# The second FFN of a gated cross-attention block: eight tiles of 112 tokens, or seven of 128

## The chip, the cores and the metric

The kernel runs on one core of one Trainium2 chip. The metric is the device time of one execution in microseconds. Before the change it is 579.47 us (median of three runs, 579.12 to 579.60).

## What is computed

The input x has 8 sequences of 112 tokens with 256 features (896 tokens in all). Two layers follow, each a gated cross-attention against 375 context tokens and a gated FFN. The change touches only the last step, the FFN of the second layer. Its operands are rounded to an FP4 grid in blocks of 16 values:

```python
def fp4_linear(x, w):
    return jnp.einsum('bsk,nk->bsn', fp4_quant_dequant(x), fp4_quant_dequant(w))
gate = fp4_linear(x, w_gate)          # 256 -> 704 features
y = fp4_linear(x, w_up)
h = jax.nn.silu(gate) * y
return fp4_linear(h, w_down)          # 704 -> 256 features
...
x = x + jnp.tanh(g_ffn[1]) * _L1_ffn_ref(_layernorm(x, axis=-1), L1_ffn_w_gate, L1_ffn_w_up, L1_ffn_w_down)
```

Every token is computed by itself, so the 896 tokens can be cut into tiles anywhere.

## The kernel before, in words

All engines run hand-written instruction streams that meet only through semaphores. The tokens lie on the partitions: x is a tile of 112 partitions by 8 sequences by 256 features. The order of work in the attention is written out in the strings ORDER and DRAIN; DRAIN[1] is the last turn of the second attention and already holds the first pieces of the FFN: FZ transposes the first normalised and quantised tokens, FG0 to FG3 are the four matmul parts of gate and up for the first tile.

The second FFN runs tile by tile, a tile being one sequence of 112 tokens (NB is 8, SQ is 112). Per tile b:

- PE computes gate and up in four parts of 352 columns (`gate_and_up`, L1470; f_zT, the transposed tokens, is the stationary operand), transposes the next quantised tokens (`transpose_z`, L1454), then works on older tiles: `down(b - 2)` (L1710) and `transpose_h(b - 1)` (L1700).
- ACT applies silu (L825), copies the transposed tokens out of PSUM (`move_zT`, L679), takes absolute values (L835) and copies the transposed hidden values (L839, two copies per tile).
- DVE runs `hidden(b)`: product of silu and up (L1292), the block maxima (L1297), scales (L1298 to L1300), the division (L1301), the grid rounding (L1303, L1304, L1307) and half of the rescaling (L1310). In between stands `finish(b - 2)` (L1275), which multiplies the result of `down` by the gate and adds the token's residual x. Almost each of these steps waits for the one before it. After hidden(2) and hidden(3) DVE also normalises and quantises the last sequence (L1006 to L1024).
- POOL does the other half of the rescaling (L615).
- SP stores each finished tile with one DMA (L512).

Three rules order the streams: `down(m)` waits until `finish(m - 1)` has read PSUM bank 7; `gate_and_up` waits for silu and for L1292 of the tile before; the steps of `hidden` follow each other. After the last tile come `down(6)`, `transpose_h(7)`, `down(7)` on PE and `finish(6)`, `finish(7)` on DVE. Near the end of the attention SP loads parts of the queries with small SBUF-to-SBUF DMAs (L444), three for each sequence.

```python
            for b in range(NB):
                if b:
                    for part in range(4):
                        gate_and_up(b, part)
                if b + 1 < NB:
                    transpose_z(b + 1)
                if b >= 2:
                    down(b - 2)
                if b:
                    transpose_h(b - 1)
```

Of the kernel before, what the change touches and what calls it, by code (L numbers as in the profile page):

```python
# [18 lines left out]
ALU = mybir.AluOpType  # L19
ACT = mybir.ActivationFunctionType  # L20
# [26 lines left out]
INF = 1e30  # L47
Z_STEPS, H_STEPS = 10, 9
Z_PARTS = ((), (), (0, 1), (2, 3, 4), (5,), (6, 7), (8,), (9,))
ROUND_INT = 1.5 * 2.0 ** 23  # L50
# [24 lines left out]
)  # L75
# [13 lines left out]
BANK_OF = {"Q": (1,), "K": (0, 0), "V": (1, 0, 1), "X": (0, 1), "QX": (0,)}  # L89
OUT_BANK = 1  # L90


# [44 lines left out]
def build_program(nc, a, out):  # L137
    ctx = ExitStack()
    with ctx:
# [150 lines left out]
        at[0] = 0  # L290
        f_h = Fp4Tiles("hstep", H_STEPS, take, SQ, NF)
        f_zT = take(128, [HALF, SQ])
        f_sil = take(SQ, [NF])
        f_hq = take(SQ, [FP])
        f_hT = take(128, [FC, SQ])
        f_o = take(SQ, [NB, D])

# [29 lines left out]
        for l in range(2):  # L327
# [8 lines left out]
            for n in ("ctx_loaded", "rows_loaded"):  # L336
# [5 lines left out]
                                            "hstep", "habs_ready", "hqa_ready", "hqb_ready", "hT_mm", "hT_ready", "down_mm", "y_ready")}  # L342
        y_stored = sem("y_stored")

# [4 lines left out]
        def _(sp):  # L349
# [157 lines left out]
            for turn in range(NB):  # L507
                turn_transfers(1, turn)

            for b in range(NB):  # L510
                sp.wait_ge(g1["y_ready"], b + 1)
                sp.dma_start(out[:, bass.ds(b, 1), :], f_o[:, bass.ds(b, 1), :]).then_inc(y_stored, 16)  # L512
            sp.wait_ge(y_stored, 16 * NB)


        @block.gpsimd
        def _(pool):
# [91 lines left out]
            def rescale_h(b):  # L609

                pool.wait_ge(g1["hstep"], (b + 1) * H_STEPS)
                if b:
                    pool.wait_ge(g1["hT_mm"], b)
                half = f_h.wide[1] // 2
                pool.tensor_tensor(f_h.blocks(f_hq[:, 0:NF])[:, half:], f_h.blocks(f_h.grid)[:, half:],  # L615
                                   f_h.scale[:, half:].unsqueeze(2).to_broadcast([SQ, half, BLK]), ALU.mult
                                   ).then_inc(g1["hqb_ready"], 1)

            rescale_z(NB - 2)
            pool.wait_ge(g1["pad_ready"], 1)  # L620
            for b in range(NB):
                rescale_h(b)
                if b == 3:
                    rescale_z(NB - 1)
# [3 lines left out]
        def _(act):  # L628
# [101 lines left out]
            def attention(l):  # L730
# [14 lines left out]
                for turn in range(NB + 1):  # L745
                    for kind, k, n in turn_items(l, turn):
# [8 lines left out]
                        elif kind == "FZ":  # L755
                            move_zT(0)
                        elif kind == "T":
# [61 lines left out]
            load_functions(SILU_SET)  # L819
            for b in range(NB + 1):  # L820
                if b < NB:
                    act.wait_ge(g1["gate_mm"], b + 1)
                    if b:
                        act.wait_ge(g1["hstep"], (b - 1) * H_STEPS + 1)
                    act.activation(f_sil.rearrange("p (a n) -> p a n", a=2), psum[0:SQ, 0:2, 0:NF // 2], ACT.Silu  # L825
                                   ).then_inc(g1["sil_ready"], 1)
# [6 lines left out]
                if b < NB:  # L833
                    act.wait_ge(g1["hstep"], b * H_STEPS + 6)
                    act.activation(f_h.const, f_h.norm, ACT.Abs).then_inc(g1["habs_ready"], 1)  # L835
                if b:
                    act.wait_ge(g1["hT_mm"], b)
                    for k, n in ((0, 4), (4, 2)):
                        act.activation(f_hT[:, k:k + n, :], banks[4 + k // 4][:, 0:n * SQ].rearrange("p (f n) -> p f n", f=n), ACT.Copy  # L839
                                       ).then_inc(g1["hT_ready"], 1)  # L840
# [3 lines left out]
        def _(dve):  # L844
# [427 lines left out]
            def finish(m):  # L1272

                dve.wait_ge(g1["down_mm"], m + 1)
                dve.scalar_tensor_tensor(f_o[:, m, :], banks[7][0:SQ, 0:D], gates[0:SQ, 3:4], x[:, m, :], ALU.mult, ALU.add  # L1275
                                         ).then_inc(g1["y_ready"], 1)

            def hidden(b):
# [11 lines left out]
                dve.wait_ge(g1["sil_ready"], b + 1)  # L1290
                up = psum[0:SQ, 2:7:4, 0:NF // 2] if b == 0 else psum[0:SQ, 2:4, 0:NF // 2]
                step_of(dve.tensor_tensor(q.src.rearrange("p (a n) -> p a n", a=2), up,  # L1292
# [12 lines left out]
                if b >= 2:  # L1305
# [4 lines left out]
                dve.tensor_tensor(q.blocks(f_hq[:, 0:NF])[:, 0:half], q.blocks(q.grid)[:, 0:half],  # L1310
                                  q.scale[:, 0:half].unsqueeze(2).to_broadcast([SQ, half, BLK]), ALU.mult
                                  ).then_inc(g1["hqa_ready"], 1)
# [12 lines left out]
            finish(NB - 2)  # L1325
            finish(NB - 1)


        @block.tensor
        def _(pe):  # L1330
# [126 lines left out]
            def gate_and_up(b, part):  # L1457

                w, c = divmod(part, 2)
                if part == 0:  # L1460
                    pe.wait_ge(g1["zT_ready"], b + 1)
                    if b:
                        pe.wait_ge(g1["sil_ready"], b)
                    else:
                        pe.wait_ge(attn[1]["nmax_ready"], NB * H)
                elif part == 2 and b:
                    pe.wait_ge(g1["hstep"], (b - 1) * H_STEPS + 1)
                bank = banks[6] if b == 0 and part == 3 else banks[part]
                for kk in range(HALF):
                    last = pe.matmul(bank[0:SQ, 0:NF // 2], f_zT[:, kk, :], wT1[w][:, kk * FP + c * (NF // 2):kk * FP + (c + 1) * (NF // 2)],  # L1470
                                     start=kk == 0, stop=kk == HALF - 1)
                if c:
                    last.then_inc(g1["up_mm" if w else "gate_mm"], 1)

            def attention(l):
# [109 lines left out]
                for turn in range(NB + 1):  # L1585
                    for kind, k, n in turn_items(l, turn):
# [19 lines left out]
                        elif kind == "FZ":  # L1606
                            transpose_z(0)
                        elif kind == "FG":
# [86 lines left out]
            def transpose_h(m):  # L1695

                pe.wait_ge(g1["hqa_ready"], m + 1)
                pe.wait_ge(g1["hqb_ready"], m + 1)
                for f in range(FC):
                    last = pe.transpose(banks[4 + f // 4][:, (f % 4) * SQ:(f % 4 + 1) * SQ], f_hq[:, f * 128:f * 128 + 128],  # L1700
                                        ident[0:SQ, 0:SQ])
                last.then_inc(g1["hT_mm"], 1)

            def down(m):
# [4 lines left out]
                for f in range(FC):  # L1709
                    last = pe.matmul(banks[7][0:SQ, 0:D], f_hT[:, f, :], wT1[2][:, f * D:(f + 1) * D], start=f == 0, stop=f == FC - 1)  # L1710
                last.then_inc(g1["down_mm"], 1)

            for b in range(NB):
# [12 lines left out]


# [93 lines left out]
```

## Time and profile before

| | |
|---|---|
| median of the runs | 579.47 us |
| time of the profiled execution | 575.78 us |
| its span, first to last instruction | 574.0 us |
| PE busy | 476.6 us (83%) |
| DVE busy | 392.4 us (68%) |
| ACT busy | 255.1 us (44%) |
| POOL busy | 132.8 us (23%) |
| mean granted TensorE clock | 0.922 of full |

The shares are means over stages that differ. The second FFN is the last 84 us or so of the span. A line of a timeline gives start, duration, engine, source line, operation, and in brackets how long the engine had been idle and what released it. Records of one line that follow each other are merged (x12 means twelve). A matmul with fp32 operands leaves two records.

### The profile page before, as it was taken

To read this page: it belongs to the slowest core of one execution; us is meant where nothing else is said; L and a number is where in the kernel's file an instruction comes from. 1 tells how busy PE (TensorE), PEld (TensorE's weight loads), DVE (VectorE), ACT (ScalarE), POOL (GpSimd) and SP (SyncE) were. 2 spreads that over 40 slices of the span, in tenths; PEclk is the share of its full clock that TensorE was granted. 3 is DMA by queue.
4 is the path that set the end of the run, shared out by engine and by line. 5 is a ranking of instruction groups with operands and counts; after the bars stand their busy time and mean duration, and the time that the engine had idled before them with its cause. 6 is when DMAs were issued, how large, how long until landed. Compare 5 with 4: busy or idle time off the path is not lost.

```text
span 574.0 us, 10785 instructions
## 1 busy us (share of the span) xinstructions
PE 476.6 (83%) x4003; PEld 322.5 (56%) x4003; DVE 392.4 (68%) x1214; ACT 255.1 (44%) x566; POOL 132.8 (23%) x147
## 2 busy tenths in 40 slices
PE   5667549999999979967655899999999989898986
PEld 2444327667666646733443566666676566565664
DVE  4366538788698576388995557685685784488882
ACT  3423207658558534524641255365464445351320
POOL 2202002353753651501101112122122100011110
PEclk8787659999999997987997799999999999999997
DMA  4877866466355380140006463653643600000000
GB/s 113 189 145 275 250 115 144 106 134 148 98 113 130 81 177 33 36 94 15 27 13 118 130 134 99 141 126 94 131 107 67 134 2 2 1 0 18 9 17 25
DMA packets 42343, 54.37 MB, mean 95 GB/s; under 512 B 19068, under 2 KB 35260, under 8 KB 40718
## 3 DMA queue, kind: packets, MB, share of 16 engines
q1 hardware_dynamic: 42018, 53.15, 39.9%
q8 instruction: 32, 0.52, 0.4%
q10 hardware_dynamic: 272, 0.52, 0.3%
q14 instruction: 21, 0.17, 0.1%
HBM read 40.53 MB, written 12.95 MB: 93 GB/s over the span
## 4 chain that ended last, share of the span: by engine, by line
DVE 27%; PE 27%; issue 14%; ACT 3%; DMA 1%; POOL 1%; SPq 0%; DVEq 0%; ACTq 0%; POOLq 0%
PE psum L1424 4%; PE psum L1510 3%; PE psum L1523 3%; PE psum L1492 3%; DVE arena L1068 2%; PE psum L1556 2%; PE psum L1441 2%; PE psum L1402 2%; PE psum L1352 2%; PE psum L1710 1%; DVE arena L1304 1%; DVE arena L1301 1%; DVE arena L1297 1%; DVE arena L1292 1%; ACT arena L835 1%
## 5 line engine op out<-in xcount | busy, mean ns | idle before, releaser
L1492 PE MATMUL psum<-arena 99*112 99x375 bf16 (+1 forms) x256 | 86.5, 356 | 35.6 <-issue 18.7
L760 ACT ACTIVATE arena<-psum 125x448 f32<-125x448 f32 x192 | 94.2, 543 | 47.4 <-PE psum L1510 45.6
L1064 DVE TENSOR_REDUCE arena<-psum 112x1 f32<-112x375 f32 x128 | 66.1, 543 | 31.5 <-PE psum L1492 28.8
L1068 DVE CUSTOM_DVE_ANT_0 arena<-psum,maskqk 112x375 bf16<-112x375 f32 x128 | 68.3, 545 | 19.0 <-issue 17.6
L532 POOL TENSOR_TENSOR arena<-arena 128x750 f32<-128x750 f32 (+1 forms) x32 | 34.0, 1063 | 197.8 <-ACT arena L724 197.8
L1510 PEld LDWEIGHTS psum<-arena 102*125 102x125 bf16 x768 | 66.9, 140 | 14.0 <-ACT arena L760 3.8
L1510 PE MATMUL psum<-arena 102*125 102x112 bf16 x768 | 71.1, 224 | 2.0 <-ACT arena L760 2.0
L1492 PEld LDWEIGHTS psum<-arena 99*112 99x112 bf16 (+1 forms) x256 | 33.6, 134 | 63.5 <-issue 47.7
L1523 PE MATMUL psum<-arena 125*32 125x112 f32 x1536 | 57.8, 269 | 0.0
L1424 PE MATMUL psum<-arena,w_k 128*128 128x375 f32 x128 | 53.3, 545 | 1.0 <-DVE arena L995 1.0
L1441 PE MATMUL psum<-w_v,arena 128*125 128x256 f32 x192 | 53.0, 402 | 1.1 <-ACT arena L715 1.1
L715 ACT ACTIVATE arena<-psum 125x256 f32<-125x256 f32 x48 | 18.3, 382 | 70.0 <-PE psum L1441 70.0
L1441 PEld LDWEIGHTS psum<-w_v,arena 128*125 128x125 f32 x192 | 36.9, 200 | 12.5 <-issue 4.5
L1523 PEld LDWEIGHTS psum<-arena 125*32 125x32 f32 x1536 | 34.2, 110 | 15.7 <-issue 12.7
L995 DVE SCALAR_TENSOR_TENSOR arena<-psum,b_k,arena 128x375 f32<-128x375 f32 x32 | 19.4, 607 | 33.3 <-PE psum L1424 30.4
L537 POOL TENSOR_TENSOR arena<-arena 128x750 bf16<-128x750 f32 (+1 forms) x32 | 34.1, 1065 | 32.2 <-ACT arena L728 32.2
L1470 PE MATMUL psum<-wT,arena 128*112 128x352 f32 x128 | 39.6, 460 | 0.4 <-ACT arena L679 0.4
L1352 PE MATMUL psum<-identb 128*128 128x512 bf16 x117 | 35.7, 406 | 3.3 <-POOL identb L526 3.3
L1506 PE MATMUL psum<-identb,maskqk 112*125 112x448 bf16 x96 | 35.5, 369 | 1.1 <-DMA arena<-arena 0.6
L728 ACT ACTIVATE arena<-arena 128x750 bf16<-128x750 f32 (+1 forms) x32 | 19.5, 611 | 33.7 <-POOL arena L532 33.7
L1424 PEld LDWEIGHTS psum<-arena,w_k 128*128 128x128 f32 x128 | 26.2, 219 | 14.4 <-issue 4.6
L1710 PE MATMUL psum<-wT,arena 128*112 128x256 f32 x96 | 26.4, 434 | 7.2 <-DVE arena L1275 6.3
(201 smaller groups left out, 745.2 us busy)
## 6 DMA issues: line engine op xcount, KB each, us to landing
k_scr<-arena SPq DMA_DIRECT2D x48, 187.5 KB, 2.8
arena<-k_scr SPq DMA_DIRECT2D x16, 562.5 KB, 6.5
arena<-k_scr SPq DMA_DIRECT2D x16, 375.0 KB, 7.8
arena<-in_ctx_n SPq DMA_DIRECT2D x8, 375.0 KB
arena<-k_scr SPq DMA_DIRECT2D x16, 187.5 KB, 9.0
arena<-in_ctx_T SPq DMA_DIRECT2D x8, 375.0 KB, 3.4
q_scr<-arena SPq DMA_DIRECT2D x48, 56.0 KB, 2.7
arena<-q_scr SPq DMA_DIRECT2D x16, 168.0 KB, 3.1
```

The source lines that it names most:

```text
L537: pool.tensor_tensor(parts[:, 2], rest, parts[:, 1], ALU.subtract).then_inc(s[low], 1)
L760: act.activation(pr[k % NP], t_bank[k % 2][0:KP, 0:GROUP * SQ], ACT.Exp).then_inc(s["p_ready"], 1)
L1064: dve.tensor_reduce(nmax[:, k:k + 1], s_bank[at_bank][0:SQ, 0:SK], AX.X, ALU.max, negate=True).then_inc(s["nmax_ready"], 1)
L1068: dve.tensor_tensor_reduce(masked[at_bank], s_bank[at_bank][0:SQ, 0:SK], maskqk[:, :], 1.0, -2 * INF, ALU.add, ALU.max, accum_out=nmax[:, ...
L1352: pe.matmul(bank, identb[:, 0, :], identb[:, :, :], start=True, stop=True)
L1424: last = pe.matmul(bank[:, 0:SK], w_k[l][:, kk, k * 128:k * 128 + 128], ctxT[:, kk, :], start=kk == 0, stop=kk == HALF - 1)
L1441: last = pe.matmul(bank[0:KP, 0:D], ctxT[:, kk, k * KP:(k + 1) * KP], w_v[l][:, kk, :], start=kk == 0, stop=kk == HALF - 1)
L1470: last = pe.matmul(bank[0:SQ, 0:NF // 2], f_zT[:, kk, :], wT1[w][:, kk * FP + c * (NF // 2):kk * FP + (c + 1) * (NF // 2)], start=kk == 0, ...
L1492: pe.matmul(s_bank[at % NS][0:SQ, 0:SK], qx[i][0:rows, k, :], kx[i][0:rows, k, :], start=True, stop=True).then_inc(s["s_mm"], 1)
L1506: pe.matmul(t_bank[k % 2][0:KP, 0:GROUP * SQ], maskqk[:, c * KP:(c + 1) * KP], identb[0:SQ, :, 0:SQ], start=True, stop=False, skip_group_c ...
L1510: last = pe.matmul(t_bank[k % 2][0:KP, j * SQ:(j + 1) * SQ], kx[i][0:ROWS_T, h, c * KP:(c + 1) * KP], qx[i][0:ROWS_T, h, :], start=not l, ...
L1523: last = pe.matmul(pv_bank[32 * j:32 * j + 32, g * SQ:(g + 1) * SQ], vx[i][:, c, GROUP * g + j, :], pr[k % NP][:, j * SQ:(j + 1) * SQ], st ...
```

## The change

The hidden part of the second FFN is cut into NT = 7 tiles of TOK = 128 tokens. The tokens are still normalised, quantised and transposed per sequence of 112, but f_zT now keeps all 896 of them side by side, and a tile takes 128 columns of it. A tile thus needs the transposes of two sequences, so one more (FZ1) is done in the last turn of the attention and the loop runs one ahead (b + 2). The residual x is needed in rows of 128 as well: SP copies x into a new tile f_x with 14 DMAs (a sequence that spans two tiles goes in two pieces), 13 of them as soon as sequences 0 to 6 are done and the last when sequence 7 is. finish reads f_x and waits for these copies. The outputs go from tiles of 128 to the layout of 112 with 14 DMAs in place of 8.

```diff
@@ -46,6 +46,8 @@
+TOK = 128
+NT = NB * SQ // TOK
@@ -71,7 +73,7 @@
-    "T0 Z0 T1 T2 ZR T3 PV0 Z1 Z2 PV1 T4 T5 PV2 Z3 Z4 PV3 T6 T7 PV4 Z5 Z6 PV5 T8 T9 PV6 Z7 PV7 T10 T11 PV8 PV9 FZ PV10 PV11 E D FG0 FG1 G FG2 OUT FG3",
+    "T0 Z0 T1 T2 ZR T3 PV0 Z1 Z2 PV1 T4 T5 PV2 Z3 Z4 PV3 T6 T7 PV4 Z5 Z6 PV5 T8 T9 PV6 Z7 PV7 T10 T11 PV8 PV9 FZ0 PV10 PV11 E FZ1 D FG0 FG1 G FG2 OUT FG3",
@@ -88,6 +90,9 @@
+MOVES = [b + 1 + sum((n + 1) * SQ > m * TOK > n * SQ for n in range(b + 1) for m in range(1, NT)) for b in range(NB)]
@@ -288,12 +293,13 @@
-        f_h = Fp4Tiles("hstep", H_STEPS, take, SQ, NF)
-        f_zT = take(128, [HALF, SQ])
...
-        f_hT = take(128, [FC, SQ])
-        f_o = take(SQ, [NB, D])
+        f_h = Fp4Tiles("hstep", H_STEPS, take, TOK, NF)
+        f_zT = take(128, [HALF, NB * SQ])
...
+        f_hT = take(128, [FC, TOK])
+        f_x = take(TOK, [NT, D])
+        f_o = take(TOK, [NT, D])
@@ -507,10 +513,28 @@
+            def pieces(n, size, other):
+                at, left = n * size, size
+                while left:
+                    rows = min(left, other - at % other)
+                    yield at // other, at % other, at - n * size, rows
+                    at, left = at + rows, left - rows
+
+            sp.wait_ge(attn[1]["pv_mm"], (NB - 1) * STEPS)
             for b in range(NB):
-                sp.wait_ge(g1["y_ready"], b + 1)
-                sp.dma_start(out[:, bass.ds(b, 1), :], f_o[:, bass.ds(b, 1), :]).then_inc(y_stored, 16)
-            sp.wait_ge(y_stored, 16 * NB)
+                sp.wait_ge(attn[1]["x_done"], b + 1)
+                if b == NB - 1:
+                    sp.wait_ge(rows_moved, 16 * MOVES[NB - 2])
+                for t, row, q, rows in pieces(b, SQ, TOK):
+                    sp.dma_start(f_x[row:row + rows, t, :], x[q:q + rows, b, :]).then_inc(rows_moved, 16)
+            sp.wait_ge(rows_moved, 16 * MOVES[NB - 1])
+            for t in range(NT):
+                sp.wait_ge(g1["y_ready"], t + 1)
+                for b, q, row, rows in pieces(t, TOK, SQ):
+                    sp.dma_start(out[q:q + rows, b, :], f_o[row:row + rows, t, :]).then_inc(rows_moved, 16)
+            sp.wait_ge(rows_moved, 16 * 2 * MOVES[NB - 1])
@@ -613,12 +637,12 @@
-            for b in range(NB):
+            for b in range(NT):
                 rescale_h(b)
@@ -676,7 +700,7 @@
-                act.activation(f_zT, banks[6][:, 0:HALF * SQ].rearrange("p (f n) -> p f n", f=HALF), ACT.Copy
+                act.activation(f_zT[:, :, m * SQ:(m + 1) * SQ], banks[6][:, 0:HALF * SQ].rearrange("p (f n) -> p f n", f=HALF), ACT.Copy
@@ -817,26 +841,26 @@
-            for b in range(NB + 1):
-                if b < NB:
+            for b in range(NT + 1):
+                if b < NT:
...
-                if b + 1 < NB:
-                    move_zT(b + 1)
+                if b + 2 < NB:
+                    move_zT(b + 2)
@@ -1272,7 +1296,8 @@
                 dve.wait_ge(g1["down_mm"], m + 1)
-                dve.scalar_tensor_tensor(f_o[:, m, :], banks[7][0:SQ, 0:D], gates[0:SQ, 3:4], x[:, m, :], ALU.mult, ALU.add
+                dve.wait_ge(rows_moved, 16 * MOVES[NB - 1 if m == NT - 1 else NB - 2])
+                dve.scalar_tensor_tensor(f_o[:, m, :], banks[7][0:TOK, 0:D], gates[0:TOK, 3:4], f_x[:, m, :], ALU.mult, ALU.add
@@ -1448,8 +1473,10 @@
-                elif m == 1:
+                elif m == 2:
                     pe.wait_ge(g1["hstep"], 1)
+                else:
+                    pe.wait_ge(g1["zT_ready"], m)
@@ -1458,7 +1485,7 @@
                 if part == 0:
-                    pe.wait_ge(g1["zT_ready"], b + 1)
+                    pe.wait_ge(g1["zT_ready"], b + 2)
@@ -1467,7 +1494,7 @@
-                    last = pe.matmul(bank[0:SQ, 0:NF // 2], f_zT[:, kk, :], wT1[w][:, kk * FP + c * (NF // 2):kk * FP + (c + 1) * (NF // 2)],
+                    last = pe.matmul(bank[0:TOK, 0:NF // 2], f_zT[:, kk, b * TOK:(b + 1) * TOK], wT1[w][:, kk * FP + c * (NF // 2):kk * FP + (c + 1) * (NF // 2)],
@@ -1707,22 +1734,22 @@
-            for b in range(NB):
+            for b in range(NT):
...
-                if b + 1 < NB:
-                    transpose_z(b + 1)
+                if b + 2 < NB:
+                    transpose_z(b + 2)
...
-            down(NB - 2)
-            transpose_h(NB - 1)
-            down(NB - 1)
+            down(NT - 2)
+            transpose_h(NT - 1)
+            down(NT - 1)

```

## Rows read from the trace of the kernel before

**Rows 1.** The chain that ended last, two pieces: start us, us, what.

```profile
547.12 0.89 DVE arena L1292
548.03 0.90 DVE arena L1297
```

**Rows 2.** The timeline, tiles 5 to 7 of the second FFN.

```profile
533.25 4.90 PE L1470 MATMUL psum<-wT,arena 128*112 128x352 f32 x16
...
539.31 0.88 DVE L1292 TENSOR_TENSOR arena<-psum,arena 112x704 f32<-112x704 f32 x1
...
541.41 4.90 PE L1470 MATMUL psum<-wT,arena 128*112 128x352 f32 x16
...
547.12 0.88 DVE L1292 TENSOR_TENSOR arena<-psum,arena 112x704 f32<-112x704 f32 x1
...
549.51 4.90 PE L1470 MATMUL psum<-wT,arena 128*112 128x352 f32 x16
...
554.92 0.88 DVE L1292 TENSOR_TENSOR arena<-psum,arena 112x704 f32<-112x704 f32 x1
555.84 0.89 DVE L1297 TENSOR_REDUCE arena<-arena 112x44 f32<-112x704 f32 x1
```

**Rows 3.** Lines by form: the same DVE operation on 112 and on 128 partitions.

```profile
L1297 DVE TENSOR_REDUCE arena<-arena 112x44 f32<-112x704 f32 x8 | 7.1, 886 | 0.3
...
L1095 DVE TENSOR_REDUCE w_scale<-w 128x48 f32<-128x768 f32 x6 | 5.7, 942 | 0.0
```

**Rows 4.** Lines by form: PE weight loads of 128 and 112 columns, ACT copies.

```profile
L1424 PEld LDWEIGHTS psum<-arena,w_k 128*128 128x128 f32 x128 | 26.2, 219 | 14.4 <-issue 4.6 <-DVE arena L995 2.4
...
L1710 PEld LDWEIGHTS psum<-wT,arena 128*112 128x112 f32 x96 | 19.0, 204 | 12.5 <-issue 6.7 <-ACT arena L839 1.1
...
L839 ACT ACTIVATE arena<-psum 128x448 f32<-128x448 f32 x8 | 4.2, 528 | 7.4 <-PE psum L1700 7.4
...
L839 ACT ACTIVATE arena<-psum 128x224 f32<-128x224 f32 x8 | 2.8, 349 | 0.0
```

**Rows 5.** The timeline at the end of the kernel.

```profile
561.61 5.25 PE L1710 MATMUL psum<-wT,arena 128*112 128x256 f32 x12 [4.03 <-DVE arena L1275]
...
562.34 1.13 POOL L615 TENSOR_TENSOR arena<-arena 112x352 f32<-112x352 f32 x1 [6.69 <-DVE arena L1307]
...
566.69 0.74 PE L1700 MATMUL psum<-ident,arena 112*128 112x112 f32 x6
...
567.47 0.79 ACT L839 ACTIVATE arena<-psum 128x448 f32<-128x448 f32 x2 [7.41 <-PE psum L1700]
...
568.31 2.84 PE L1710 MATMUL psum<-wT,arena 128*112 128x256 f32 x12 [0.88 <-ACT arena L839]
571.19 0.48 DVE L1275 SCALAR_TENSOR_TENSOR arena<-psum,gates,x 112x256 f32<-112x256 f32 x1 [3.82 <-PE psum L1710]
```

**Rows 6.** Queues: issue (min/median/max ns) and landing of lines 444 and 512.

```profile
L444 SPq DMA_DIRECT2D arena<-arena x48: 502/589/1424, 70.9 to 476.3; - x48
...
DMA to landing us min/median/max: 1.6/3.0/8.1
...
L512 SPq DMA_DIRECT2D out<-arena x8: 317/317/328, 517.3 to 571.7; - x8
...
out<-arena SPq DMA_DIRECT2D x8, 112.0 KB, 1.9
```

**Rows 7.** The timeline, the first finish.

```profile
516.78 0.48 DVE L1275 SCALAR_TENSOR_TENSOR arena<-psum,gates,x 112x256 f32<-112x256 f32 x1
```

**Rows 8.** The timeline, where the second early transpose goes.

```profile
487.96 0.54 ACT L763 ACTIVATE arena<-psum 128x448 f32<-128x448 f32 x1 [0.19 <-PE psum L1523]
...
489.04 2.53 PE L1470 MATMUL psum<-wT,arena 128*112 128x352 f32 x8
```

**Rows 9.** Stretches: PE, PEld, DVE, ACT, POOL busy (count), granted clock, DMA, GB/s.

```profile
557.50:561.50 4.00, 0.07 (x1) 0.00 (x0) 2.97 (x6) 1.47 (x3) 0.00 (x0) 0.78 0.00 0
561.50:564.00 2.50, 2.39 (x6) 1.84 (x7) 1.29 (x2) 0.00 (x0) 1.13 (x1) 0.50 0.16 46
```

More of the change, by code:

```diff
@@ L290, in build_program @@
         at[0] = 0
-        f_h = Fp4Tiles("hstep", H_STEPS, take, SQ, NF)
-        f_zT = take(128, [HALF, SQ])
-        f_sil = take(SQ, [NF])
-        f_hq = take(SQ, [FP])
-        f_hT = take(128, [FC, SQ])
-        f_o = take(SQ, [NB, D])
+        f_h = Fp4Tiles("hstep", H_STEPS, take, TOK, NF)
+        f_zT = take(128, [HALF, NB * SQ])
+        f_sil = take(TOK, [NF])
+        f_hq = take(TOK, [FP])
+        f_hT = take(128, [FC, TOK])
+        f_x = take(TOK, [NT, D])
+        f_o = take(TOK, [NT, D])
         z_at = [0]
@@ L342, in build_program @@
                                             "hstep", "habs_ready", "hqa_ready", "hqb_ready", "hT_mm", "hT_ready", "down_mm", "y_ready")}
-        y_stored = sem("y_stored")
+        rows_moved = sem("rows_moved")
         block = ctx.enter_context(nc.Block())
@@ L615, in rescale_h @@
                 pool.tensor_tensor(f_h.blocks(f_hq[:, 0:NF])[:, half:], f_h.blocks(f_h.grid)[:, half:],
-                                   f_h.scale[:, half:].unsqueeze(2).to_broadcast([SQ, half, BLK]), ALU.mult
+                                   f_h.scale[:, half:].unsqueeze(2).to_broadcast([TOK, half, BLK]), ALU.mult
                                    ).then_inc(g1["hqb_ready"], 1)
@@ L755, in attention @@
                         elif kind == "FZ":
-                            move_zT(0)
+                            move_zT(k)
                         elif kind == "T":
@@ L824, in _ @@
                         act.wait_ge(g1["hstep"], (b - 1) * H_STEPS + 1)
-                    act.activation(f_sil.rearrange("p (a n) -> p a n", a=2), psum[0:SQ, 0:2, 0:NF // 2], ACT.Silu
+                    act.activation(f_sil.rearrange("p (a n) -> p a n", a=2), psum[0:TOK, 0:2, 0:NF // 2], ACT.Silu
                                    ).then_inc(g1["sil_ready"], 1)
-                if b + 1 < NB:
-                    move_zT(b + 1)
+                if b + 2 < NB:
+                    move_zT(b + 2)
                 if b == 1:
@@ L832, in _ @@
                     load_functions(SILU_SET)
-                if b < NB:
+                if b < NT:
                     act.wait_ge(g1["hstep"], b * H_STEPS + 6)
@@ L838, in _ @@
                     for k, n in ((0, 4), (4, 2)):
-                        act.activation(f_hT[:, k:k + n, :], banks[4 + k // 4][:, 0:n * SQ].rearrange("p (f n) -> p f n", f=n), ACT.Copy
+                        act.activation(f_hT[:, k:k + n, :], banks[4 + k // 4][:, 0:n * TOK].rearrange("p (f n) -> p f n", f=n), ACT.Copy
                                        ).then_inc(g1["hT_ready"], 1)
@@ L1290, in hidden @@
                 dve.wait_ge(g1["sil_ready"], b + 1)
-                up = psum[0:SQ, 2:7:4, 0:NF // 2] if b == 0 else psum[0:SQ, 2:4, 0:NF // 2]
+                up = psum[0:TOK, 2:7:4, 0:NF // 2] if b == 0 else psum[0:TOK, 2:4, 0:NF // 2]
                 step_of(dve.tensor_tensor(q.src.rearrange("p (a n) -> p a n", a=2), up,
@@ L1310, in hidden @@
                 dve.tensor_tensor(q.blocks(f_hq[:, 0:NF])[:, 0:half], q.blocks(q.grid)[:, 0:half],
-                                  q.scale[:, 0:half].unsqueeze(2).to_broadcast([SQ, half, BLK]), ALU.mult
+                                  q.scale[:, 0:half].unsqueeze(2).to_broadcast([TOK, half, BLK]), ALU.mult
                                   ).then_inc(g1["hqa_ready"], 1)
@@ L1324, in _ @@
                         output_tokens(NB - 1, part)
-            finish(NB - 2)
-            finish(NB - 1)
+            finish(NT - 2)
+            finish(NT - 1)
         @block.tensor
@@ L1606, in attention @@
                         elif kind == "FZ":
-                            transpose_z(0)
+                            transpose_z(k)
                         elif kind == "FG":
@@ L1699, in transpose_h @@
                 for f in range(FC):
-                    last = pe.transpose(banks[4 + f // 4][:, (f % 4) * SQ:(f % 4 + 1) * SQ], f_hq[:, f * 128:f * 128 + 128],
-                                        ident[0:SQ, 0:SQ])
+                    last = pe.transpose(banks[4 + f // 4][:, (f % 4) * TOK:(f % 4 + 1) * TOK], f_hq[:, f * 128:f * 128 + 128],
+                                        ident[:, :])
                 last.then_inc(g1["hT_mm"], 1)
@@ L1709, in down @@
                 for f in range(FC):
-                    last = pe.matmul(banks[7][0:SQ, 0:D], f_hT[:, f, :], wT1[2][:, f * D:(f + 1) * D], start=f == 0, stop=f == FC - 1)
+                    last = pe.matmul(banks[7][0:TOK, 0:D], f_hT[:, f, :], wT1[2][:, f * D:(f + 1) * D], start=f == 0, stop=f == FC - 1)
                 last.then_inc(g1["down_mm"], 1)
-            for b in range(NB):
+            for b in range(NT):
                 if b:
```

## The prediction, made before the change was run

> **What bounds the kernel now.** I read the chain of waits first. From the first tile of the second FFN to the last it runs through DVE, step after step of `hidden`, with ACT's absolute value between; [rows 1] are two links, a product and the maxima behind it. The timeline then gives the pace. L1292, which opens a tile on DVE, starts at 539.31, 547.12 and 554.92 [rows 2]: a tile costs DVE 7.81 us. PE is close behind: its gate and up parts for the same tiles end at 533.25 + 4.90 = 538.15, at 546.31 and at 554.41, that is 1.16, 0.81 and 0.51 us before DVE needs them [rows 2]. PE's period (541.41 to 549.51) is 8.10 us, longer than DVE's, and it holds out only because two earlier tiles, in which DVE also quantises sequence 7, let it get ahead. So DVE sets the end, with PE a fraction of a microsecond under it.
>
> **Part 1, one tile fewer.** DVE, ACT and POOL work along the free dimension, and 704 columns stay 704 columns; only the partitions go from 112 to 128. Is that free? L1297 reduces 112x704 in 886 ns and L1095 reduces 128x768 in 942 ns [rows 3]. The 64 extra columns at about 1 ns each explain the whole 56 ns, so 16 more partitions cost nothing. Were time proportional to tokens, the second would be 886 x 128/112 x 768/704 = 1,105 ns. So a tile of 128 costs DVE what a tile of 112 does, and the eighth, a plain one, goes: **-7.81 us**.
>
> **Part 2, PE per tile.** Gate and up stream 352 and `down` 256 columns as before; the token tile is the stationary side. Weight loads run beside matmuls: those of 112 columns take 204 ns in L1710, those of 128 columns 219 ns in L1424 [rows 4], while a matmul record of gate and up takes 4.90/16 = 306 ns [rows 2] and one of `down` 2.84/12 = 237 ns [rows 5]. Scaled by columns, 204 x 128/112 = 233 ns, still under 237. I take 0 between matmuls; the other bound, all the growth (29 ns on 28 loads) exposed, is 0.81 us a tile, below as a rival. The six `transpose_h` records stream 128 columns for 112: 0.74 x 16/112 = 0.1 us at most, 0.08 taken. In the loop this eats slack: before the last tile (now tile 6) PE has 0.81 - 2 x 0.08 = 0.65 us left, so it is hidden. At the end it is on the path once: **+0.08 us**.
>
> The Trainium skill ("TensorE: Matmul & The Clock Gate", section "LDWEIGHTS (loading the stationary operand)") says that a weight load's time goes with its columns and not with the contraction, which speaks against this change. The trace agrees in part: 7% more time for 14% more columns. By that rule with all loads exposed the sum would be the rival's, 1.6 us worse.
>
> **Part 3, ACT.** Silu and absolute value keep 704 columns. The two copies of L839 grow from 448 to 512 and from 224 to 256 columns; the slope is (528 - 349)/224 = 0.8 ns a column [rows 4], so 51 + 26 ns. In the loop ACT waits anyway; at the end, before the last `down`, **+0.08 us**.
>
> **Part 4, the copies of x.** SP issues 13 DMAs behind the last three query loads, which are on the path, and start no later than 476.3 [rows 6]. The copies come after them in the same queue, so they don't delay them; nothing critical stands behind them on SP. An issue costs SP 0.32 to 0.59 us [rows 6], so 13 are out by about 485. The fourteenth needs sequence 7, and only the last `finish` needs it. The first `finish` starts at 516.78 [rows 7], 30 us later; each copy (at most 112 KB) lands like an output, in 1.9 us, or like the small copies, in 3.0 and at worst 8.1 us [rows 6]. Cost 0, hidden by the first two tiles; without that cover it would be the slower rival. The added wait in `finish` stands on DVE before L1307. L1297 of a later tile already has three waits and starts 0.04 us after L1292 ends (554.92 + 0.88 to 555.84 [rows 2]), so a wait that is already met costs nothing; the other end is 0.05 us for each of seven.
>
> **Part 5, FZ1.** PE's second transpose falls where PE waits for ACT's copy at 487.96 to 488.50, and ACT's `move_zT(1)`, 224 columns like the shorter L839 (349 ns [rows 4]), follows that copy, ending near 488.9; the first gate and up matmul starts at 489.04 [rows 8]. Cost 0; if the copy comes late, up to 0.3 us. In exchange the loop does one transpose less on PE.
>
> **Part 6, the outputs.** Fourteen in place of eight; only the last tile's two count. `finish` ends at 571.67 and the span at 574.0 [rows 5], with one issue (317 ns) and a landing of 1.9 us [rows 6]. The second piece waits for the first issue: +0.32 (like L512) to +0.59 us (like L444). I take **+0.40**, nearest L512.
>
> The Trainium skill ("DMA: Bandwidth & Descriptors", section "Rules for kernel authors") warns that transfers under 64 KB pay mostly overhead and should be merged; this change splits 112 KB into pieces down to 16 KB. The trace agrees: 3.5 KB take 3.0 us in the median, 112 KB 1.9 us. If the two last pieces ran one after the other, the sum would be 1.9 in place of 0.40.
>
> **The sum.** -7.81 + 0.08 + 0.08 + 0.40 = -7.25 us. Against the profiled execution, 575.78, that is 568.5. Its own time lies 3.7 us under the median shown, 579.47, so I carry the difference over: **572.2 us**.
>
> **Rivals.**
> *The clock at the end.* PE idles 4.03 us before `down(6)`, and the granted clock is 0.50 behind it [rows 9]: the lower level, 1.2 GHz. So `down(6)` takes 5.25 us, and `down(7)`, at the full 2.4 GHz, 2.84 [rows 5]; the difference is 2.41. The new end has the same gap, since PE waits for `finish(4)` as it now waits for `finish(5)`, but where in it the clock falls and rises can shift. If `down(5)` ran at full clock, it would start near 553.8 and end near 556.6, after the hidden values are ready (562.34 + 1.13 - 7.81 = 555.66), so all is gained: 569.8. If the last `down` is slow too, and the transposes: +2.41 + 0.6, 575.2. Same shape speaks for neither: 8% each.
> *PE takes over.* With all load growth exposed PE's period is 8.10 + 0.08 + 0.81 = 8.99 against 7.81. The 1.16 of slack shrinks to 0.27 at tile 5 and to -0.91 at tile 6, and 24 loads of the two last `down`s add 0.70: 1.6 us of the gain is lost, **573.9**. Against it: 233 is under 237. 5%.
> *Cost goes with tokens.* Then seven tiles of 7.81 x 128/112 = 8.93 cost 62.5 us like eight of 7.81, and 0.56 comes on top: **580.0**. [Rows 3] are against it. 3%.
> *The copies of x come late (slower than before).* `finish(0)` on DVE waits for 13 copies, and L1307, everything behind it and PE's `down(1)` wait with it. It beats the gain once the thirteenth lands later than 516.8 + 7.25 = 524.0, that is if they ran one after the other at over 47/13 = 3.6 us each from 476.9 on. At 4.0 us each the thirteenth lands at 528.9, 12.1 late: **584.3**. Landings up to 8.1 us are in the trace [rows 6], but under load and overlapped, and nothing makes one copy wait for another. 3%.
> That the change doesn't do what it says I rule out: the loops over `hidden` run to NT, seven.
>
> **How the numbers follow.** Forecast case 72%, clock 16%, PE 5%, tokens 3%, late copies 3%, 1% for what I don't see. The range takes in the clock cases and PE: 569.4 to 575.8. A measurement can tell 0.2%, 1.2 us, from no change. Faster: forecast, clock and PE, 0.93; within: most of tokens, 0.03; slower: late copies and the rest, 0.04.
>
> **What would show it.** After the change L1292 should be there seven times at 0.88 us and a pace of 7.8 us; L1275 of tile 0 should not wait for a DMA; PE's gate and up should end 0.4 to 0.8 us before L1292 of the last tile; the last `finish` should end 2.7 us before the span does. DVE steps of over 0.95 us on 128 partitions, a wait of L1292 for PE at tiles 5 and 6, or an idle DVE before the first L1275 would each make the prediction wrong.

## The result, and the profile after

| | before | after |
|---|---|---|
| median | 579.30 us (4 runs, 578.99 to 579.60) | 572.55 us (4 runs, 570.46 to 574.00) |
| ratio | | 0.990, 95% interval 0.9854 to 0.9946 |
| profiled execution, its span | 575.78, 574.0 us | 571.19, 569.4 us |

Two other comparisons, described below, gave medians of 572.44 and 573.37 us for the changed kernel against 580.07 and 579.66 for the one before, with ratios of 0.9865 (0.9846 to 0.9884) and 0.9832 (0.9775 to 0.9889). A ratio leaves out the executions over 1.5% above the fastest of their kernel, which in the last comparison are three of the changed kernel's six; the medians of all executions there give 0.989. By the medians of the three comparisons the change makes the kernel 1.1 to 1.3% faster; the forecast was 572.2 us.

The two profiles differ by only 4.6 us, and the first thing to ask is where the rest went. The whole-kernel span is the wrong ruler here. ACT's last copy of the maxima (the 48x112 activation that frees the last query loads) starts at 474.79 before and at 477.13 after: the changed kernel is 2.3 us late before its first changed instruction. From there to the end of the span it is 574.0 - 474.79 = 99.21 us before and 569.4 - 477.13 = 92.27 after, a difference of 6.94. I call this the **stage** below and compare kernels by it.

The 2.3 us are the sum of three pieces, read from the same ACT copy in earlier turns. Ahead of the first turn of the second attention the changed kernel is 0.83 us late (320.44 against 319.61); that turn takes 25.08 us in place of 22.64, 2.44 more; and the last turn gives 0.93 back (17.84 in place of 18.77). For the largest piece, first the stretch of the kernel before, then the same of the kernel after (columns: stretch, its length, busy time of PE, PEld, DVE, ACT, POOL, granted clock, DMA share, GB/s):

```profile
core 0: us, PE busy (x) PEld busy (x) DVE busy (x) ACT busy (x) POOL busy (x), PEclk, DMA share, GB/s
...
325.00:330.00 5.00, 5.00 (x30) 3.86 (x28) 3.83 (x16) 2.08 (x5) 1.51 (x1) 1.00 0.59 171
```

```profile
325.00:330.00 5.00, 3.96 (x10) 2.55 (x11) 2.02 (x10) 0.00 (x0) 0.10 (x1) 0.56 0.52 135
```

In the one PE has the full clock (1.00) from 325 to 330 us and runs 30 matmul records; in the other it has 0.56, mostly the lower level, and runs 10. No instruction of the program differs there. What moved is the end of a stretch at the lower clock.

The second FFN itself, the timeline of the last two tiles (start, duration, engine, line; L1497 and L1317 are now the gate and up matmuls and the product):

```profile
535.70 4.90 PE L1497 MATMUL psum<-wT,arena 128*128 128x352 f32 x16
...
541.67 0.88 DVE L1317 TENSOR_TENSOR arena<-psum,arena 128x704 f32<-128x704 f32 x1
...
543.89 4.90 PE L1497 MATMUL psum<-wT,arena 128*128 128x352 f32 x16
...
549.49 0.88 DVE L1317 TENSOR_TENSOR arena<-psum,arena 128x704 f32<-128x704 f32 x1
```

The pace on DVE is 549.49 - 541.67 = 7.82 us for 128 tokens, what [rows 2] show for 112. PE's gate and up end at 540.60 and 548.79, that is 1.07 and 0.70 us before DVE needs them, against 1.16 and 0.81 for the same tiles before. DVE by line from 495 us on (busy, mean ns | idle before):

```profile
L1322 DVE TENSOR_REDUCE arena<-arena 128x44 f32<-128x704 f32 x7 | 6.2, 886 | 0.2
...
L1317 DVE TENSOR_TENSOR arena<-psum,arena 128x704 f32<-128x704 f32 x7 | 6.2, 884 | 0.0
L1328 DVE TENSOR_SCALAR arena<-arena 128x704 f32<-128x704 f32 x7 | 3.7, 527 | 6.5 <-ACT arena L859 6.5
...
L1300 DVE SCALAR_TENSOR_TENSOR arena<-psum,gates,arena 128x256 f32<-128x256 f32 x7 | 3.4, 484 | 8.5 <-PE psum L1737 8.3
```

Seven of each in place of eight, and L1322, the block maxima, takes the 886 ns that L1297 took in [rows 3]. The first product of each kernel, before and after:

```profile
495.89 0.89 DVE L1292 TENSOR_TENSOR arena<-psum,arena 112x704 f32<-112x704 f32 x1
```

```profile
498.24 0.89 DVE L1317 TENSOR_TENSOR arena<-psum,arena 128x704 f32<-128x704 f32 x1
```

From the first product to the last DVE takes 554.92 - 495.89 = 59.03 us before and 549.49 - 498.24 = 51.25 after: 7.78 us less, which is the whole gain. Weight loads and copies, lines by form over the whole run:

```profile
L1497 PEld LDWEIGHTS psum<-wT,arena 128*128 128x128 f32 x112 | 20.7, 190 | 10.7 <-ACT arena L703 0.7
...
L1737 PEld LDWEIGHTS psum<-wT,arena 128*128 128x128 f32 x84 | 18.3, 225 | 10.9 <-issue 6.5 <-ACT arena L863 1.2
...
L863 ACT ACTIVATE arena<-psum 128x512 f32<-128x512 f32 x7 | 4.1, 581 | 7.6 <-PE psum L1727 7.6
...
L863 ACT ACTIVATE arena<-psum 128x256 f32<-128x256 f32 x7 | 2.6, 376 | 0.0
```

The loads of 128 columns take 225 ns where [rows 4] have 204 for 112 columns, but the groups of 16 records still take 4.90 us: the growth is hidden. The copies grew by 53 and 27 ns. The end, by the timeline and by two stretches of granted clock:

```profile
556.16 5.46 PE L1737 MATMUL psum<-wT,arena 128*128 128x256 f32 x12 [4.13 <-DVE arena L1300]
...
556.89 1.12 POOL L639 TENSOR_TENSOR arena<-arena 128x352 f32<-128x352 f32 x1 [6.68 <-DVE arena L1332]
...
561.42 0.86 PE L1727 MATMUL psum<-ident,arena 128*128 128x128 f32 x6
...
562.31 0.87 ACT L863 ACTIVATE arena<-psum 128x512 f32<-128x512 f32 x2 [7.61 <-PE psum L1727]
...
563.24 2.86 PE L1737 MATMUL psum<-wT,arena 128*128 128x256 f32 x12 [0.96 <-ACT arena L863]
566.13 0.48 DVE L1300 SCALAR_TENSOR_TENSOR arena<-psum,gates,arena 128x256 f32<-128x256 f32 x1 [3.99 <-PE psum L1737]
```

```profile
552.00:556.10 4.10, 0.03 (x1) 0.00 (x0) 3.06 (x6) 1.55 (x3) 0.00 (x0) 0.82 0.00 0
556.10:559.00 2.90, 2.83 (x7) 2.33 (x8) 1.24 (x2) 0.00 (x0) 1.12 (x1) 0.50 0.16 45
```

This answers to [rows 5] and [rows 9] step by step. PE waits 4.13 us for `finish(4)`, the clock behind the wait is 0.50, `down(5)` takes 5.46 us and `down(6)` 2.86. What is new there is small growth: the last two `finish` steps lie 4.47 us apart against 4.30 before, +0.17. `down(5)` at the lower clock is 0.21 longer than `down(6)` was, which moves the `finish` behind it by 0.20; that is the clock and not the 16 tokens, as `down(5)` took 5.25 us again in the second repeat (experiment 1). The last `finish` ends at 566.61 and the span at 569.4, 2.79 us later, against 2.33 before: +0.46 for the second output piece. Together with the 7.78 us this gives -7.78 + 0.17 + 0.20 + 0.46 = -6.95, the difference of the stages to a hundredth. The copies of x and the first `finish`:

```profile
L531 SPq DMA_DIRECT2D arena<-x x14: 512/592/1563, 479.3 to 497.6; - x14
...
DMA to landing us min/median/max: 1.8/2.1/3.2
```

```profile
519.13 0.48 DVE L1300 SCALAR_TENSOR_TENSOR arena<-psum,gates,arena 128x256 f32<-128x256 f32 x1
```

The copies are issued from 479.3 on, each costs SP 0.59 us and lands 2.1 us later; the bracket that would name a wait is missing behind the first `finish`. The outputs, by size (KB each, median us to landing), first and last of seven:

```profile
out<-arena SPq DMA_DIRECT2D x2, 112.0 KB, 1.9
...
out<-arena SPq DMA_DIRECT2D x2, 16.0 KB, 1.6
```

### The profile page after: what moved, and what is told of

Read it like the earlier page. It is cut to its first block, busy times and chain, and to the rows that moved or that the text cites. A ratio compares the mean times of both kernels' runs of the same rounds, so it can differ in the third digit from the quotient of the medians.

```text
span 569.4 us, 10722 instructions
## 1 busy us (share of the span) xinstructions
PE 471.9 (83%) x3969; PEld 323.7 (57%) x3969; DVE 386.1 (68%) x1203; ACT 253.4 (45%) x562; POOL 131.4 (23%) x146
## 4 chain that ended last, share of the span: by engine, by line
PE 28%; DVE 26%; issue 14%; ACT 3%; SPq 1%; DMA 1%; POOL 1%; DVEq 0%; ACTq 0%; POOLq 0%
PE psum L1449 5%; PE psum L1550 3%; PE psum L1537 3%; PE psum L1519 3%; DVE arena L1092 2%; PE psum L1583 2%; PE psum L1427 2%; PE psum L1466 2%; PE psum L1377 2%; PE psum L1737 1%; DVE arena L1329 1%; DVE arena L1326 1%; DVE arena L1322 1%; DVE arena L1317 1%; DVE arena L1088 1%
## 5 line engine op out<-in xcount | busy, mean ns | idle before, releaser
L1497 PE MATMUL psum<-wT,arena 128*128 128x352 f32 x112 | 34.7, 460 | 0.4 <-ACT arena L703 0.4
L1737 PE MATMUL psum<-wT,arena 128*128 128x256 f32 x84 | 23.9, 444 | 7.1 <-DVE arena L1300 6.1
```

What stands on the lines that cost most here:

```text
L1497: last = pe.matmul(bank[0:TOK, 0:NF // 2], f_zT[:, kk, b * TOK:(b + 1) * TOK], wT1[w][:, kk * FP + c * (NF // 2):kk * FP + (c + 1) * (NF / ...
```

## Experiments

All kernels start from the changed one. "Stage" is the measure explained above; for the changed kernel it is 92.27 us in its first profile.

**1. The changed kernel once more** (no edit).

> The changed kernel unchanged. My theory (DVE sets the pace of the second FFN, one tile of 7.81 us goes, 0.56 us comes back at the end) expects 572.2 us, 7.2 us under the kernel before; its first four times lay between 570.5 and 574.0, and in the profiled one the 2.3 us by which sequence 7's maxima came late arose before the FFN, where no instruction differs, in a stretch at the lower TensorE clock. So I expect the spread again, with the FFN stage (from ACT's last copy of the maxima to the end of the span) at 92.3 us as in that profile. If the spread were made by the change inside the FFN, the stage would vary by 2 to 3 us with the time.

Measured: 572.44 us (5 runs, 571.70 to 573.94), stage 570.3 - 479.06 = 91.24. A second repeat on another chip:

> The changed kernel once more, on the same chip as early_warm, for a comparison side by side and to see how far its times scatter: 572.4 us in the median, single times from 570 to 575.

Measured: 573.37 us (6 runs, 565.29 to 574.73), stage 572.7 - 480.66 = 92.04 (its profiled execution, 574.73 us, is the slowest of the six). So the stage varies by 1.0 us between three profiles while the start of the stage varies by 3.5 us (477.13 to 480.66). The 1.0 us sits in one place: from `finish(4)` to `finish(5)` it is 6.13, 5.04 and 5.92 us, as `down(5)` ran at the lower clock for more or less of its length. The times of the kernel before, close together at first, scattered as much once there were more of them: 575.63 to 582.31 in 17 runs. One single time of the changed kernel, 565.29 with a mean granted clock of 0.936, is the fastest of its 15 and has no profile.

**2. The moves alone, with eight tiles of 112.**

```diff
-TOK = 128
+TOK = 112
-                    pe.wait_ge(g1["zT_ready"], b + 2)
+                    pe.wait_ge(g1["zT_ready"], min(b + 2, NB))
-                                        ident[:, :])
+                                        ident[0:TOK, 0:TOK])
```

> Eight tiles of 112 again, but with everything else of the change: residuals copied to f_x (8 DMAs), the second early transpose FZ1, the loop running one transpose ahead, the wait in finish. Theory: all of that is hidden, 579.3 us, within 0.5 us of the kernel before. Rival (the copies or FZ1 cost something that the lost tile had to pay for): 1 us or more above it.

Measured: 579.58 us (12 runs, 576.40 to 582.53) against 580.07, ratio 0.9991 (0.9965 to 1.0017); stage 578.9 - 479.92 = 98.98, before 99.21. Of these 0.23 us 0.17 are `down(6)`, 5.08 in place of 5.25 us. The last two products on DVE:

```profile
552.28 0.88 DVE L1317 TENSOR_TENSOR arena<-psum,arena 112x704 f32<-112x704 f32 x1
...
560.08 0.88 DVE L1317 TENSOR_TENSOR arena<-psum,arena 112x704 f32<-112x704 f32 x1
```

The pace is 7.80. Copies, FZ1, the wait in `finish` and the transposes one ahead cost nothing that can be seen. As the tiles have 112 tokens, there are eight copies and eight outputs here, not fourteen of each.

**3. Seven tiles of 112.** On top of experiment 2, so that the number of partitions is what differs from the changed kernel, and with it the number of pieces in copies and outputs. It leaves out the FFN of the eighth sequence; its output is x.

```diff
-NT = NB * SQ // TOK
+NT = 7
+                if b == NT:
+                    sp.dma_start(out[:, b, :], x[:, b, :]).then_inc(rows_moved, 16)
+                    continue
-            sp.wait_ge(rows_moved, 16 * 2 * MOVES[NB - 1])
+            sp.wait_ge(rows_moved, 16 * (NB + NT))
```

> Seven tiles of 112 with the moves; the FFN of the eighth sequence is left out, its output is x after the attention. The only difference from the changed kernel is 112 in place of 128 partitions, and one output piece fewer at the end. Theory (a tile's cost does not depend on partitions): 0.56 us under the changed kernel, 571.7 to 572. Rival (cost goes with tokens): 7 x 7.81/8 = 6.8 us under it, about 565.5.

Measured: 571.86 us (6 runs, 570.65 to 576.67), 0.58 under experiment 1 on the same chip, which is less than the scatter, so the profiles have to carry the argument; stage 568.6 - 477.98 = 90.62. Products of tiles 5 and 6:

```profile
542.54 0.88 DVE L1320 TENSOR_TENSOR arena<-psum,arena 112x704 f32<-112x704 f32 x1
...
550.35 0.88 DVE L1320 TENSOR_TENSOR arena<-psum,arena 112x704 f32<-112x704 f32 x1
```

The pace is 7.81, as with 128 partitions. At its end the last two `finish` steps are 4.31 us apart and 2.29 us follow the last one, so the 0.17 and 0.5 us of the changed kernel are gone: those two terms are the price of the 16 partitions and of the split output. With 5.11 us from `finish(4)` to `finish(5)`, where the first profile of the changed kernel has 6.13 because of the clock, they make up the difference of the stages (92.27 - 90.62 = 1.65) to 0.03. The rival in which cost goes with tokens asked for 6.8 us less than the changed kernel and is out.

**4. The copies of x issued late.**

```diff
-            sp.wait_ge(attn[1]["pv_mm"], (NB - 1) * STEPS)
+            sp.wait_ge(g1["hstep"], 2 * H_STEPS + 1)
```

> The copies of x are issued only after the first product of tile 2 (513.96 us in the profile of the changed kernel), which takes their cover away. Theory: thirteen issues of 0.59 us and a landing of 2.1 us end at 523.7, the first finish waits from 519.1 to then, and as DVE sets the end the kernel gets 4.6 us longer, 577.1 us. Rival (DVE has slack there, or the copies land faster than their issues suggest): less than 1 us.

Measured: 575.56 us (4 runs, 575.32 to 576.30), stage 573.5 - 477.61 = 95.89. The issues and the first `finish`:

```profile
514.49 10.17 SPq L531 DMA_DIRECT2D arena<-x  x14
...
524.22 0.48 DVE L1300 SCALAR_TENSOR_TENSOR arena<-psum,gates,arena 128x256 f32<-128x256 f32 x1 [4.62 <-DMA arena<-x]
```

DVE waited 4.62 us for the copies, as worked out. Against the three stages of the changed kernel (mean 91.85) this is 4.0 us more, in the medians 3.1; the rest is in the same place as in experiment 1, as `down(5)` took less of the lower clock here (5.19 us from `finish(4)` to `finish(5)`). The slower rival is thus real as a mechanism: DVE has no slack to hide a late copy. It does not occur in the changed kernel because the copies have some 30 us of cover.

**5. PE's margin.** `keep_clock(n, bank)` issues n filler matmuls of 512 columns; nobody reads their result.

```diff
                         pe.wait_ge(g1["sil_ready"], b)
+                        if b >= NT - 2:
+                            keep_clock(4, banks[0])
```

> The changed kernel with four filler matmuls of 512 columns (0.85 us) on PE ahead of gate and up in each of the last two tiles. In its profile PE is ready 1.07 us before tile 5 and 0.70 us before tile 6 on DVE. Theory (DVE sets the pace, PE a fraction under it): tile 5 still hides its 0.85, tile 6 does not, and the stage from the last copy of the maxima to the end gets 0.70 - 2 x 0.85 = 1.0 us longer. Rival (PE already sets the pace): 1.7 us longer. Rival (PE has ample room): 0.

Measured: 572.78 us (4 runs, 570.01 to 575.20), stage 573.4 - 481.92 = 91.48. The timeline (L1499 is gate and up here):

```profile
546.46 0.88 DVE L1317 TENSOR_TENSOR arena<-psum,arena 128x704 f32<-128x704 f32 x1
...
549.52 4.90 PE L1499 MATMUL psum<-wT,arena 128*128 128x352 f32 x16
...
554.45 0.89 DVE L1317 TENSOR_TENSOR arena<-psum,arena 128x704 f32<-128x704 f32 x1
```

The expectation missed by its own assumption. Here `down(2)`, which in the first profile of the changed kernel took 4.51 us, mostly at the lower clock, ran in 2.83, and PE came to tile 5 1.7 us earlier. Gate and up of tile 6 ended at 554.42, 0.03 us before the product, and the pace of that tile was 7.99 in place of 7.81: 0.18 us lost. So the fillers of tile 5 cost nothing and those of tile 6 a little more than PE's margin. The changed kernel without fillers shows why. In its second repeat (experiment 1) `down(2)` also ran in 2.83 us; PE was ready 2.76 us before tile 5, not 1.07, but `down(3)` then had to wait 1.44 us for `finish(3)`, and before tile 6 PE was ready 0.72 us early. In the other two profiles it was 0.70. The margin at tile 5 thus depends on the clock that `down(2)` meets, the one at tile 6 does not. The two rivals (1.7 us or nothing) don't fit.

**6. PE kept busy in its last long wait.** The fillers stand ahead of `down(5)`.

```diff
+            keep_clock(18, banks[6])
             down(NT - 2)
             transpose_h(NT - 1)
```

> The changed kernel with 18 filler matmuls (3.8 us) on PE in its wait of 4.1 us ahead of down(5). Theory of the clock at the end: down(5), 5.46 us in its profile, runs at full clock, 2.8 us, and the time drops by up to 2.6 us, about 570.5 in the median. If the slow down(5) has another cause, or the fillers delay it, no gain or a small loss.

Measured: 570.02 us (6 runs, 565.09 to 573.40), stage 565.3 - 475.72 = 89.58. Fillers, `down(5)` and `down(6)`, and the granted clock (1.00) while `down(5)` ran:

```profile
550.66 3.83 PE L1377 MATMUL psum<-identb 128*128 128x512 bf16 x17
...
554.75 2.83 PE L1737 MATMUL psum<-wT,arena 128*128 128x256 f32 x12 [0.26 <-DVE arena L1300]
...
559.20 2.46 PEld L1737 LDWEIGHTS psum<-wT,arena 128*128 128x128 f32 x12 [1.20 <-ACT arena L863]
```

```profile
554.75:557.58 2.83, 2.83 (x14) 2.47 (x15) 1.18 (x2) 0.00 (x0) 1.12 (x1) 1.00 0.17 46
```

`down(5)` took 2.83 in place of 5.46 us. The fillers ended 0.26 us before it could start. Without fillers the `down` behind this wait of 3.5 to 4.3 us took 4.37 to 5.46 us in all eight profiles that have the wait. The clock is the cause of the slow `down(5)`, and its price in the stage is 1.7 to 2.7 us.

**7. A bank of its own for `down(5)`.**

```diff
-                dve.scalar_tensor_tensor(f_o[:, m, :], banks[7][0:TOK, 0:D], gates[0:TOK, 3:4], f_x[:, m, :], ALU.mult, ALU.add
+                dve.scalar_tensor_tensor(f_o[:, m, :], banks[6 if m == NT - 2 else 7][0:TOK, 0:D], gates[0:TOK, 3:4], f_x[:, m, :], ALU.mult, ALU.add
...
-                    pe.wait_ge(g1["y_ready"], m)
+                    pe.wait_ge(g1["y_ready"], min(m, NT - 2) if m != NT - 2 else m - 1)
                 for f in range(FC):
-                    last = pe.matmul(banks[7][0:TOK, 0:D], f_hT[:, f, :], wT1[2][:, f * D:(f + 1) * D], start=f == 0, stop=f == FC - 1)
+                    last = pe.matmul(banks[6 if m == NT - 2 else 7][0:TOK, 0:D], f_hT[:, f, :], wT1[2][:, f * D:(f + 1) * D], start=f == 0, stop=f == FC - 1)
```

> The changed kernel with down(5) written to PSUM bank 6, so that it need not wait until finish(4) has read bank 7. It then waits for ACT's copies of the transposed hidden values only (done at 554.7 us in the profile of the changed kernel, against 556.16 at which down(5) started): 1.4 us less, 571.0 us. If ACT's copies were not what comes next, the whole wait of 4.1 us would go.

Measured: 570.39 us (6 runs, 567.70 to 571.75), stage 567.7 - 477.81 = 89.89. ACT's copies and `down(5)`:

```profile
554.54 0.85 ACT L863 ACTIVATE arena<-psum 128x512 f32<-128x512 f32 x2
...
555.44 3.93 PEld L1737 LDWEIGHTS psum<-wT,arena 128*128 128x128 f32 x12 [2.95 <-ACT arena L863]
```

`down(5)` starts 0.05 us after the copies end, 0.79 us before `finish(4)` at 556.23 begins, so the bank was one reason for the wait, and the copies, queued on ACT behind the absolute value, are the next. It ran partly at the lower clock (4.54 us, granted clock 0.62).

**8. The same, and ACT's two copies ahead of the absolute value in the last tile.**

```diff
-                if b < NT:
-                    act.wait_ge(g1["hstep"], b * H_STEPS + 6)
+                for job in ("copies", "abs") if b == NT - 1 else ("abs", "copies"):
+                    if job == "abs" and b < NT:
+                        act.wait_ge(g1["hstep"], b * H_STEPS + 6)
...
-                if b:
-                    act.wait_ge(g1["hT_mm"], b)
+                    if job == "copies" and b:
+                        act.wait_ge(g1["hT_mm"], b)
```

> As the one with down(5) in bank 6, and in the last tile ACT makes its two copies before the absolute value and not after it. Then down(5) can start at about 552.9 and run at full clock, and the last transposes start when POOL's rescaling ends, 558.0 in place of 561.4: 3.4 us less than the changed kernel, about 569.0 us. Rival (PE's clock falls in the 2.2 us of idle time that remain ahead of the last transposes): 1 to 2.4 us of it are lost again.

Measured: 572.03 us (6 runs, 569.02 to 576.50), stage 568.5 - 476.92 = 91.58. `down(5)`, the last transposes, `down(6)`, and the granted clock in and behind the gap between them:

```profile
552.79 2.46 PEld L1738 LDWEIGHTS psum<-wT,arena 128*128 128x128 f32 x12 [1.20 <-ACT arena L864]
...
557.97 0.85 PE L1728 MATMUL psum<-ident,arena 128*128 128x128 f32 x6 [2.32 <-POOL arena L639]
...
559.77 4.77 PEld L1738 LDWEIGHTS psum<-wT,arena 128*128 128x128 f32 x12 [1.20 <-ACT arena L864]
```

```profile
555.60:558.00 2.40, 0.08 (x2) 0.06 (x2) 1.94 (x4) 0.00 (x0) 1.12 (x1) 1.00 0.20 55
...
560.00:565.30 5.30, 5.26 (x12) 3.64 (x12) 0.00 (x1) 0.00 (x0) 0.00 (x0) 0.50 0.00 0
```

`down(5)` moved into the gap and ran at full clock, and the last transposes start 0.15 us after POOL. But PE now idles 2.3 us ahead of them and 0.96 us behind them, and `down(6)` takes 5.49 us at the lower clock, 2.63 more than in the changed kernel. This is the rival in the expectation: of the 3.4 us hoped for, 2.6 went to the clock.

**9. The same with that gap filled**, nine fillers ahead of the last transposes.

```diff
             down(NT - 2)
+            pe.wait_ge(g1["sil_ready"], NT)
+            keep_clock(9, banks[0])
             transpose_h(NT - 1)
```

> As own_bank_early, with nine filler matmuls (1.9 us) on PE in the wait of 2.3 us ahead of the last transposes. There the last down took 5.49 us at the lower clock and down(5) 2.86. Theory: with the wait filled the last down also takes 2.9 us, the stage from the last copy of the maxima to the end falls from 91.6 to about 89.0 us, against 91.2 to 92.3 for the changed kernel, and the median comes to about 569.5 us. If the fillers end late, the last transposes start later and up to 0.3 us is lost; if the clock falls all the same, nothing is gained over own_bank_early.

Measured: 569.42 us (6 runs, 567.04 to 572.84), stage 569.3 - 480.28 = 89.02. The timeline:

```profile
556.14 2.46 PEld L1738 LDWEIGHTS psum<-wT,arena 128*128 128x128 f32 x12 [1.20 <-ACT arena L864]
...
558.84 2.11 PE L1378 MATMUL psum<-identb 128*128 128x512 bf16 x9
...
561.31 0.84 PE L1728 MATMUL psum<-ident,arena 128*128 128x128 f32 x6 [0.36 <-POOL arena L639]
...
563.12 2.86 PE L1738 MATMUL psum<-wT,arena 128*128 128x256 f32 x12 [0.96 <-ACT arena L864]
```

Both `down`s take 2.86 us. The stage is the shortest of all, 2.2 to 3.3 us under the changed kernel's. In whole times it is 569.42 against 573.37 for the changed kernel on the same chip, but the intervals of the two ratios (0.9787 to 0.9865 and 0.9775 to 0.9889) overlap: the gain is seen in the stage of one profile, not shown in the total.

That the fillers kept the clock up here is likely, but not shown. Experiments 8 and 9 have one profile each, and behind a wait of this size the clock does not always fall. `down(2)` in two profiles of the changed kernel, the first and that of the second repeat, each after the same wait and with a granted clock of 1.00 ahead of it:

```profile
530.69 4.51 PE L1737 MATMUL psum<-wT,arena 128*128 128x256 f32 x12 [1.99 <-DVE arena L1300]
```

```profile
534.22 2.83 PE L1737 MATMUL psum<-wT,arena 128*128 128x256 f32 x12 [1.99 <-DVE arena L1300]
```

## Why the prediction held

- **DVE sets the pace, and a tile costs 7.81 us whatever its partitions.** Shown: 7.82 with 128, 7.81 with seven tiles of 112 (experiment 3).
- **PE stays a fraction under it.** The slack at the last tile was 0.70 us, 0.65 forecast. Experiment 5 shows that the margin is real and small. PE's period is now 543.89 - 535.70 = 8.19 us, longer than DVE's 7.82, so the margin shrinks by some 0.37 us a tile, and by an estimate from these numbers a loop two tiles longer would let PE take over. Weight loads grew by 10% in `down` and stayed hidden. The Trainium skill ("TensorE: Matmul & The Clock Gate", "LDWEIGHTS (loading the stationary operand)") says that a load's time goes with its columns. The trace agrees in direction, 10% more time for 14% more columns, and the growth cost nothing here.
- **Copies of x, FZ1 and the added wait cost nothing.** Shown together by experiment 2 (98.98 against 99.21 us), there with eight copies; for the fourteen by the first `finish` of the changed kernel, which waits for none, and by experiment 4, which takes the cover away.
- **The small terms.** Transposes and copies at the end 0.16 forecast, 0.17 measured; the split output 0.40 forecast, 0.46 measured. The Trainium skill ("DMA: Bandwidth & Descriptors", "Rules for kernel authors") says that a transfer under 64 KB pays mostly overhead. The trace agrees: output pieces of 16 KB land in 1.6 us and those of 112 KB in 1.9, so each piece pays nearly the whole, and it matters only where nothing follows. The prediction's own comparison (3.5 KB in 3.0 us, 112 KB in 1.9) was a weak one, as it set copies between two places in SBUF beside stores to `out`; the copies of x take 1.8 us for 16 KB and 2.2 us for 112 KB.
- **The clock at the end** came out as in the profile before in two of three profiles, and 1.0 us better in the third. The price of that rival, 2.41 us, was about right: `down(5)` took 5.46 - 2.83 = 2.63 us less in experiment 6. In the rival in which PE takes over the sum is 0.1 us off: 572.2 and 1.6 make 573.8, not 573.9.
- **What the prediction did not have:** the scatter. It carried the term 575.78 to 579.47 over as if it were a constant. The start of the stage moves by several microseconds from run to run in the changed kernel and its variants; the kernel before has one profile, but its times scatter as much. The median came out 0.35 us from the forecast, and that closeness is in part luck: the four executions lay between 570.46 and 574.00. The profiled pair shows only 4.6 of the 6.75 us between the medians for the same reason. With the stages in its place the sum is 92.27 - 99.21 = -6.94 in the first pair against -7.25 forecast, and -7.4 against the mean of the three.

What stays open is the cause of the scatter. Part of it is the first turn of the second attention, in which a stretch at the lower clock ends 2 to 3 us later in some runs than in others (from one copy of the maxima to the next the turn takes 22.0 to 22.8 us in seven of the twelve profiles and 24.1 to 25.1 in five). That is not the largest part. The copy of the maxima ahead of this turn already lies anywhere from 318.66 to 326.24 us, and in the second repeat, which has the latest one, the turn is a short one. The last turn varies from 17.7 to 20.1 us. None of these stretches holds an instruction that the change touches.

## What to carry to other kernels

Where the bound engine works along the free dimension, fill the partitions: going from 112 to 128 took one tile in eight away at no cost per tile on that engine, and the price was only in what the wider tile and the two layouts need at the very end. Look also at the margin of the next engine, which here was 0.70 us. Move data between layouts early, behind work that the bound engine has anyway, and work out how late it may come. When something at the end of a chain is taken out, look at what idles next: here a wait of PE of 4.1 us cost 1.7 to 2.7 us in clock, and in experiment 8 waits of 2.3 and 0.96 us went with 2.6 of the 3.4 us to be gained.

## What was not expected of the hardware

A short wait on PE was enough for the lower clock, but not always. In experiment 8 PE idled for 2.3 us and the granted clock was still 1.00 at the end of it and over the six transposes behind it; after 0.96 us more of idle time the whole next `down` ran at 0.50. The same wait of 1.99 us ahead of `down(2)` was followed by a granted clock of 0.62 over that `down` in one profile of the changed kernel and of 1.00 in another. The Trainium skill ("TensorE: Matmul & The Clock Gate", "What's actually happening") says that the throttled state is the default and that activity releases it. The trace agrees: with fillers in the long wait of experiment 6 the clock stayed at 1.00. And the scatter of one kernel on one core from run to run, 6.7 us in 17 runs, is as large as the whole gain of this change; a stage counted from a fixed event repeated within 1.0 us in three profiles.
